# Time-mix stage: another order of a trip's steps on TensorE, VectorE, ScalarE and GpSimd

**Profiler page.** One profiled execution on the slowest core, in us unless ns is written; L12 is line 12 of the kernel. 1 busy time (PEld: TensorE's weight loads), 2 busy tenths in 40 slices (PEclk: granted clock), 3 DMA queues, 4 the chain that ended last, 5 costly groups with the idle time before them and its releaser, 6 DMA issues. The chain is left out here.

```text
span 3752.3 us, 80061 instructions
## 1 busy us (share of the span) xinstructions
PE 3486.7 (93%) x30080; PEld 3060.9 (82%) x30080; DVE 2398.9 (64%) x4170; ACT 1449.9 (39%) x2677; POOL 1264.8 (34%) x1219
## 2 busy tenths in 40 slices
PE   7999978999977999999999999999999997999996
PEld 5777756666656999989999999999999996777775
DVE  6667738888864555555555555555555554788886
ACT  2333324434433344344343433334433442444442
POOL 2222236766752222222222222222222221343433
PEclk9999989999988999999999999999999999999998
DMA  2111110000001111121111311113111112111110
GB/s 92 35 38 34 46 35 23 18 24 25 20 31 62 41 38 34 56 68 34 34 34 34 90 34 34 34 34 90 35 34 44 34 34 61 37 35 44 38 38 18
DMA packets 170278, 152.02 MB, mean 41 GB/s; under 512 B 47600, under 2 KB 165200, under 8 KB 170064
## 3 DMA queue, kind: packets, MB, share of 16 engines
q1 hardware_dynamic: 165392, 144.75, 12.8%
q10 hardware_dynamic: 4800, 6.10, 0.5%
HBM read 121.45 MB, written 29.36 MB: 40 GB/s over the span
## 5 line engine op out<-in xcount | busy, mean ns | idle before, releaser
L1927 DVE TENSOR_TENSOR x_oT_lo<-psum,x_oT_hi 128x512 fp32r<-128x512 f32 x256 | 177.1, 692 | 258.8 <-ACT x_oT_hi L1787 258.8
L1781 ACT COPY x_pT<-psum 64x256 f32<-64x256 f32 x256 | 93.9, 367 | 627.3 <-PE psum L2034 622.6
L1714 POOL TENSOR_TENSOR x_pn<-x_sc,x_rs 128x512 f32<-128x512 f32 x128 | 134.3, 1049 | 577.3 <-DVE x_rs L1900 577.3
L1765 ACT ACTIVATE x_qT<-psum,x_bq_scaled 128x256 f32<-128x256 f32 x512 | 214.7, 471 | 161.5 <-PE psum L1956 161.5
L1756 ACT ACTIVATE x_kT<-psum,cols 128x256 f32<-128x256 f32 x512 | 214.7, 470 | 104.8 <-PE psum L1956 103.1
L936 POOL TENSOR_TENSOR l_m<-l_rT,l_st 128x512 f32<-128x512 f32 x128 | 202.1, 1598 | 134.8 <-DVE l_st L1188 112.9
L169 PE MATMUL psum<-l_wproj,l_act 128*128 128x256 f32 x1024 | 229.6, 382 | 16.8 <-ACT l_act L2265 14.9
L2048 PE MATMUL psum<-x_pT,x_v 128*128 128x128 f32 x2048 | 238.9, 275 | 1.7 <-DVE x_pT L1920 1.7
L1885 DVE TENSOR_REDUCE x_mx<-psum 128x8 f32<-128x520 f32 x128 | 88.9, 694 | 233.4 <-PE psum L2013 233.4
L169 PEld LDWEIGHTS psum<-l_wproj,l_act 128*128 128x128 f32 x1024 | 191.9, 190 | 54.4 <-ACT l_act L2265 21.3
L2048 PEld LDWEIGHTS psum<-x_pT,x_v 128*128 128x128 f32 x2048 | 234.2, 192 | 2.1 <-issue 1.9
(11 more groups left out here) (266 smaller groups left out, 9015.2 us busy)
## 6 DMA issues: line engine op xcount, KB each, us to landing
x_ctxT<-in_ctxT SPq DMA_DIRECT2D x64, 256.0 KB, 2.7
scratch<-l_outt SPq DMA_DIRECT2D x32, 256.0 KB, 2.2
l_x_in<-scratch SPq DMA_DIRECT2D x32, 256.0 KB, 2.7
l_x_res<-scratch SPq DMA_DIRECT2D x32, 256.0 KB, 3.2
x_x_in<-scratch SPq DMA_DIRECT2D x32, 256.0 KB, 3.1
cross_part<-x_outt SPq DMA_DIRECT2D x32, 256.0 KB, 2.5
x_x_res<-cross_part SPq DMA_DIRECT2D x32, 256.0 KB, 3.4
x_x_in<-cross_mid SPq DMA_DIRECT2D x32, 256.0 KB, 3.0
```

The source lines that it names most:

```text
L1714: nc.gpsimd.tensor_tensor(pn[t][:], sc[t][:, :, 0:S], rs[:, t, :].unsqueeze(2).to_broadcast([P, H, S]), ALU.mult).then_inc(p_ready, 1)
L1765: nc.scalar.activation(qT[:, h, :], bank(PS, 4 + h // 2, [2, T])[:, h % 2, :], ACT.Identity, bias=bq_scaled[:, hs, h:h + 1], scale=SCALE). ...
L1781: nc.scalar.copy(dst, src).then_inc(pT_ready[1], 1)
L1927: nc.vector.tensor_tensor(oT[1][part], bank(PS, (5, 6, 7, 0)[n], [4, P]), oT[0][part].bitcast(F32), ALU.subtract).then_inc(o_lo, 1)
```

**Timings so far.**

- time, median of 3 runs: 3749.97 us (3748.71 to 3752.04)
- time of the profiled execution: 3754.12 us
- its span in the trace: 3752.3 us
- busy over the whole span: TensorE 93%, VectorE 64%, ScalarE 39%, GpSimd 34%
- time-mix stage, 880 to 920 us: busy of 40 us: TensorE 36.86, VectorE 34.72, ScalarE 16.44, GpSimd 28.66
- granted TensorE clock in 40 us windows from 600 to 1080 us: 0.96 in seven, 1.00 in five

**Computes.**

```python
xa = _ln(x, ln1_w, ln1_b)
sx = concatenate([state[:, 1:2] - xa[:, :1], xa[:, :-1] - xa[:, 1:]], axis=1)
xxx = einsum('blfd,fde->blfe', tanh((xa + sx * maa_x) @ maa_w1).reshape(b, l, 5, 32), maa_w2)
xm = xa[:, :, None] + sx[:, :, None] * (maa_stack + xxx)
xk, xw, xv, xr, xg = (xm[:, :, j] for j in range(5))
w = exp(-exp(time_decay + tanh(xw @ td_w1) @ td_w2))      # 32 heads of 8
r, k, v = xr @ Wr.T, xk @ Wk.T, xv @ Wv.T
g = silu(xg @ Wg.T)
def step(s, rkvw):                                        # a scan over the 64 tokens
    a = k_t[..., :, None] * v_t[..., None, :]
    out = einsum('bhi,bhij->bhj', r_t, u * a + s)
    return a + w_t[..., :, None] * s, out
og = group_norm(out)                                      # over the 8 of each head
x1 = x + og * g @ Wo.T
xc = _ln(x1, ln2_w, ln2_b)
sx2 = concatenate([state[:, 0:1] - xc[:, :1], xc[:, :-1] - xc[:, 1:]], axis=1)
rr = sigmoid((xc + sx2 * ffn_maa_r) @ Wfr.T)
kk = square(relu((xc + sx2 * ffn_maa_k) @ Wfk.T))
return x1 + rr * (kk @ Wfv.T)
```

**Patch.** The lists of four engines are put in another order. No step, lead, wait, buffer or instruction is added or removed. On TensorE `front_turn` goes ahead of `gather(1)`, `spread(2)` ahead of `centre`, `spread(4)` from between `mix` and `mix_last` to behind `out_projection`, `receptance` and `value` ahead of `ffn_in`, `ffn_gate` directly behind `ffn_in`, and `gather(0)` behind both. On VectorE `product(3)` goes from ahead of the group norm's reciprocal to behind `mix(2)`, `gate` and some products and scans earlier or later. On ScalarE `receptance` goes ahead of `square`, `back_normalise` ahead of `decay_in` and `gate`, and `key` and `front_normalise` to the end. On GpSimd `initial` and `late_setup` go behind `read_out(7)`.

```diff
--- before.py
+++ after.py
@@ -970,12 +970,11 @@
                 g.tensor_tensor(outt[:], mo[:], x1[:], ALU.add).then_inc(out_ready, 1)
 
             pr.staggered(pool, [
-                (2, front_edge), (1, read_out(0)), (1, read_out(1)),
-                (1, read_out(2)), (0, back_edge), (0, gate), (2, mixed(0)), (2, mixed(1)),
-                (2, mixed(2)), (2, mixed(3)), (0, back_norm), (1, read_out(3)),
-                (1, read_out(4)), (0, back_shift), (2, late_setup), (3, front_norm),
-                (1, read_out(5)), (1, read_out(6)), (2, initial), (1, read_out(7)),
-                (2, mixed(4)), (0, final)])
+                (2, front_edge), (1, read_out(0)), (1, read_out(1)), (1, read_out(2)),
+                (0, back_edge), (0, gate), (2, mixed(0)), (2, mixed(1)), (2, mixed(2)),
+                (2, mixed(3)), (0, back_norm), (1, read_out(3)), (1, read_out(4)),
+                (0, back_shift), (3, front_norm), (1, read_out(5)), (1, read_out(6)),
+                (1, read_out(7)), (2, late_setup), (2, initial), (2, mixed(4)), (0, final)])
 
         @block.scalar
         def _(act_e):
@@ -1104,10 +1103,10 @@
                              ).then_inc(tr_ready, 1)
 
             pr.staggered(act_e, [
-                (1, decay), (2, front_turned), (0, square), (0, deviation), (1, receptance),
-                (2, shift_tanh), (0, group_norm), (1, gate), (2, decay_in),
-                (0, back_normalise), (0, back_turned), (2, decay_out), (1, late_setup),
-                (0, ffn_in), (3, front_normalise), (2, value), (2, key), (0, ffn_gate)])
+                (1, decay), (2, front_turned), (1, receptance), (0, square), (0, deviation),
+                (2, shift_tanh), (0, group_norm), (0, back_normalise), (2, decay_in),
+                (1, gate), (0, back_turned), (2, decay_out), (1, late_setup), (2, value),
+                (0, ffn_in), (0, ffn_gate), (2, key), (3, front_normalise)])
 
         @block.vector
         def _(dve):
@@ -1268,13 +1267,13 @@
 
             pr.staggered(dve, [
                 (1, product(0)), (1, product(1)), (0, gathered), (1, scan(0)), (2, shift),
-                (1, bonus_out), (2, shifted_in), (1, product(2)), (1, scan(1)), (1, scan(2)),
-                (1, product(3)), (0, group_norm), (0, normalised), (2, mix(0)), (2, mix(1)),
-                (2, mix(2)), (1, product(4)), (2, mix(3)), (2, mix(4)), (0, back_norm),
-                (0, back_statistics), (1, product(5)), (1, scan(3)), (1, scan(4)),
-                (3, front_norm), (0, back_key), (1, product(6)), (0, back_receptance),
-                (1, scan(5)), (1, scan(6)), (1, product(7)), (1, scan(7)), (1, gate),
-                (2, bonus_in), (0, ffn_out)])
+                (1, bonus_out), (1, product(2)), (2, shifted_in), (1, scan(1)), (1, scan(2)),
+                (0, group_norm), (0, normalised), (2, mix(0)), (2, mix(1)), (2, mix(2)),
+                (1, product(3)), (2, mix(3)), (1, scan(3)), (0, back_norm),
+                (0, back_statistics), (1, product(4)), (2, mix(4)), (1, product(5)),
+                (1, scan(4)), (3, front_norm), (1, product(6)), (1, gate), (0, back_key),
+                (0, back_receptance), (1, scan(5)), (1, product(7)), (1, scan(6)),
+                (1, scan(7)), (2, bonus_in), (0, ffn_out)])
 
         @block.tensor
         def _(pe):
@@ -1441,11 +1440,11 @@
                 pr.project_rows(kk, half_wfv, 3, DC).then_inc(fv_ps, 1)
 
             pr.staggered(pe, [
-                (0, gather(1)), (2, front_turn), (0, centre), (1, spread(2)), (0, variance),
-                (2, shift_in), (2, mix), (1, spread(4)), (2, mix_last), (0, out_projection),
-                (1, gate), (2, decay_in), (2, key), (2, receptance), (0, back_turn),
-                (2, decay_out), (1, spread(6)), (1, gather(0)), (0, ffn_in), (2, value),
-                (0, ffn_gate), (2, spread(0)), (0, ffn_out), (2, bonus_in)])
+                (2, front_turn), (0, gather(1)), (1, spread(2)), (0, centre), (0, variance),
+                (2, shift_in), (2, mix), (2, mix_last), (0, out_projection), (1, spread(4)),
+                (1, gate), (2, key), (2, decay_in), (0, back_turn), (1, spread(6)),
+                (2, decay_out), (2, receptance), (2, value), (0, ffn_in), (0, ffn_gate),
+                (1, gather(0)), (0, ffn_out), (2, spread(0)), (2, bonus_in)])
 
 
 HALVES = 4
```

**Forecast.** The prediction took a ring of waits through all engines to bound the time-mix trip: +1.5 us over 14 trips, +21 us, plus +7 us for low clock, gave 3777 us, range 3755 to 3798.

**Outcome.** The kernel now needs 1.5% more time.

The changed kernel takes 3806.03 us (3805.24 to 3813.55) against 3749.73 us: 1.0154 times the kernel before, 95% interval 1.0136 to 1.0171. It is 56 us slower, above the predicted range. The profiled execution took 3813.55 us, the longest of the four, so what is summed from its trace comes out a few us above the medians.

The account below looks back on a forecast made before the run.

Parts of the forecast that it names:

- the reasoning on waits: Time-mix stage: the change removes no work, so only waits count; they add 1.5 us to each undisturbed trip.
- the price put on the low clock: Time-mix trips: more low-clock stretches after TensorE's waits gather in the group-norm path, 0.5 us a trip, +7 us.
- The group-norm path gets shorter by 0.6 us: Second gather to output projection: one product leaves VectorE's queue ahead of the reciprocal, about 0.6 us less.
- Two steps taken out of that path are paid elsewhere: TensorE: front transpose, about 0.6 us, and spread, 1.03 us, stop filling waits there; 1.6 us paid in the trip's rest.
- The feed-forward gate right behind the matmul whose bank ScalarE must read first: TensorE's feed-forward steps: new wait of about 0.65 us against 0.16 us of a wait that goes, net +0.5 us.
- the ring: Time-mix stage: each trip is a closed path through all engines, 35.05 us from one output projection to the next.
- the 0.16 us of a wait that went: Rest of the time-mix trip: an existing wait of 0.16 us goes, set against the gate's new 0.65 us.
- Sum for an undisturbed trip: Time-mix stage: -0.6 + 1.6 + 0.5 = +1.5 us a trip, over 14 trips +21 us.
- The opposite case: Time-mix: moved steps fill idle time, low-clock stretches vanish, 0.8 us less a trip, 3738 us; faster by over 0.2% 0.16.

**Why the change is slower, and why by twice what was forecast.**

The forecast was 3777 us with a range up to 3798; the time is 3806.03 us. The direction held, and so in the main did the reasoning on waits. The step that failed is the price put on the low clock, 7 us in all, which came to about 30 us.

**The main cause of the outcome has two halves of about the same size.** One is the low granted clock of TensorE. The new order leaves TensorE idle for 0.69, 0.73 and 1.46 us in the 7 us ahead of the step `mix_last`, which stands just before the output projection, and behind that the clock stood at 0.50 for about 10.2 us, in the trip looked at, and nine of 13 trips are about as long as that one; before, the stretch was about 3.4 us, in every second trip. With matmuls whose results nobody reads put into these waits the clock stayed at 1.00: the changed kernel then took 3766.5 instead of 3806.0 us, the kernel before 3738.3 instead of 3751.4 us in the same comparison. As ratios to the kernel before, the clock costs the changed kernel 1.0154 - 1.0039 = 1.15%, 43 us, and cost the kernel before 0.34%, 13 us: 30 us of the 56. The other half is the order itself: with the clock up in both, the ratios differ by 0.73%, 27 us. By the intervals of the ratios either half is known to within about 10 us. Why the new order's stretch is three times as long stays open.

Of the clock, the Trainium skill, page TensorE: Matmul & The Clock Gate, section What's actually happening, says that the throttled state is the default and that activity releases it, with an effective 1.2 GHz in the one state and 2.4 GHz in the other. The trace agrees: the granted clock has the levels 0.50 and 1.00 here, it fell behind slices in which TensorE was busy for 1.17 and 1.02 of 2 us, and it stayed up when more matmuls stood there.

Point by point:

- **The group-norm path gets shorter by 0.6 us, since one product leaves VectorE's queue ahead of the reciprocal.** Right. From the second gather to the output projection it took 13.73 us before, 12.97 us after, and 12.82 us with the clock up: 0.9 us less. The product accounts for 0.6 of it: put back ahead of the reciprocal, with the spread back in the wait, it made the path 13.42 us long.
- **Two steps taken out of that path are paid elsewhere, 1.6 us.** Right: the spread costs 1.06 us behind the projection and the front transpose 0.53 us ahead of the gather.
- **The feed-forward gate right behind the matmul whose bank ScalarE must read first: 0.65 us of new wait, 0.5 net.** Right in kind, too small. The wait is 0.78 us in the trace, and with `value` put back between the two on TensorE and ScalarE, clock up in both, a trip fell from 37.18 to 36.17 us and the time from 3766.5 to 3749.8 us. A wait on the ring costs the whole gap, and not only ScalarE's 0.6 us: the matmul ahead of the gate starts at 807.80 and the gate at 810.47 us, 2.67 us apart, where 1.73 us is usual for such a step. Less the 0.16 us of a wait that went, the net term is 0.85 us.
- **Left out: the wait of the back transpose, the one behind the second layer norm.** At full clock TensorE reaches it 0.33 us ahead of ScalarE's normalised rows. The slow stretch hid it in the changed kernel itself.
- **Sum for an undisturbed trip: +1.5 us.** With the clock up in both kernels a trip takes 37.18 instead of 35.05 us, +2.13: -0.9 + 1.6 + 1.0 - 0.2 + 0.3, and 0.3 us that has no name.
- **The loss lies in the trips, as forecast.** GpSimd's addition that ends each trip, in the kernel before and then in the changed one:

```profile
L970 POOL TENSOR_TENSOR l_outt<-l_mo,l_x x16: 1262/1279/1287, 609.8 to 1146.4; 128x512 f32<-128x512 f32 x16
```

```profile
L970 POOL TENSOR_TENSOR l_outt<-l_mo,l_x x16: 1261/1269/1279, 615.0 to 1215.3; 128x512 f32<-128x512 f32 x16
```

  The last one starts 68.9 us later: the first is 5.2 us later, and the 15 trips between them take 63.7 us more, 4.25 us each. The gate on VectorE gives 60 us for them, as it has moved forward in its list. It stands here before and then after:

```profile
786.43 0.66 DVE L1215 SCALAR_TENSOR_TENSOR l_sg<-l_tg,psum 128x512 f32<-128x512 f32 x1
```

```profile
803.99 0.68 DVE L1214 SCALAR_TENSOR_TENSOR l_sg<-l_tg,psum 128x512 f32<-128x512 f32 x1
```

  The output projections of these trips start at 803.77 and 830.82 us, 17.3 and 26.8 us later. A step that was itself moved is a poor ruler for a trip. The whole span is only 59.4 us longer: some 9 us are given back behind the stage. From the first to the last output of the cross-attention stage on VectorE, 1905.3 us before and 1899.4 us after cover most of it. Why that stage is shorter was not tried and stays open.
- **Half a microsecond a trip for more low clock.** This is the step that failed. The clock's cost per trip, mean trip by VectorE's gate less the same with the waits filled, was 35.87 - 35.07 = 0.80 us before and 39.89 - 36.77 = 3.12 us after: +2.3 us a trip where 0.5 us had been added, over 14 to 15 trips some 30 us where 7 had been. The forecast had seen that the waits bunch ahead of the place where the clock had fallen before. It priced that as the same 3.4 us stretch in more of the trips, and not as a stretch three times as long.
- **The opposite case, 3738 us, in which the moved steps fill idle time and the slow stretches vanish.** It did not come. The kernel before with its waits filled shows what the second half of it alone is worth: 3738.3 us, but with the old order.

Filling only the 1.46 us ahead of `mix_last` was enough to keep the clock up: 3768.7 us, clock 1.00 throughout the full passes. The reverse, this wait left and the others filled, was not tried. The waits that were left, 0.69, 0.73, 0.56, 0.78 and 0.33 us, sum to 3.1 us a trip, as much as the 0.32, 1.15, 0.96, 0.56 and 0.16 us of the kernel before, where the clock did fall in every second trip:

```profile
792.02 0.70 PE L1408 MATMUL psum<-l_og,l_centre_own 128*128 128x256 f32 x2 [0.32 <-DVE l_og L1227]
...
799.13 1.17 PE L1310 MATMUL psum<-l_th,l_maa_w2a 32*128 32x256 f32 x16 [1.15 <-ACT l_th L1013]
...
802.09 1.12 PE L1318 MATMUL psum<-l_th,l_maa_w2b 32*128 32x256 f32 x4 [0.96 <-DVE l_tf L1163]
...
815.87 1.99 PE L160 MATMUL psum<-l_xk,l_wfk 128*128 128x256 f32 x8 [0.16 <-DVE l_xk L1253]
```

So the sum of a trip's waits does not tell it. Nor does the sum on the group-norm path alone tell how long the stretch is: 2.88 us in the changed kernel with the stretch of 10.2 us, 2.99 us in the kernel before with 3.4 us. And before, the same waits were followed by a slow stretch in one trip and by none in the next. What else decides stays open. Putting the real spread back into that wait, with its product on VectorE, gave 3781.3 us and left a slow stretch in every trip, about 3.4 us long in the one looked at. A wait of 1.22 us ahead of `mix_last` stayed: the spread ended early, and the mix it waits for, on VectorE, was late by one product.

**What to carry to other kernels.**

When steps of a pipelined trip are reordered, price the waits twice: once as time, and once by what TensorE's granted clock does behind them, read from rows where it has fallen before, knowing that such a row did not tell the new length here; matmuls that nobody reads, put into the waits, separate the two in one run. Where a list cannot be changed, such a filling can itself be worth it: three matmuls in one wait won 37 us by the medians and 40 us by the ratios here, and four in the kernel before made it the fastest of all, 3738.3 us. And a step moved on one engine needs its partner moved on the others: the value projection put back on TensorE alone made the kernel some 10 us slower, and on TensorE and ScalarE, with the waits filled, some 15 us faster than the same kernel without it.

**What the runs showed of the hardware.**

Filling one wait of 1.46 us took the clock from 0.90 to 1.00 over the stretch from 640 to 960 us, with waits of 0.6 to 0.8 us left on both sides of it. The cost of a low stretch was not bounded by the wait ahead of it: 1.46 us of waiting, filled, shortened the trip by 4.0 us, from 41.17 to 37.18 us. Also, low clock and waits trade against each other: the changed kernel had no wait at the back transpose, and at full clock it had one of 0.33 us.
